# K's projection ahead of W_O's product, and V's evacuation ahead of the half's first exponential

### Which function is being tuned?

```python
# x is 8 x 512 x 128 (rows b, positions c, embedding e), 16 heads of 64
x = x + attn_a(_layernorm(x), W_K, W_Q, W_V, W_O)
x = x + ffn(_layernorm(x), ...)
x = x + attn_b(_layernorm(x), ...)
x = x + ffn(_layernorm(x), ...)

# attn_a
k = jnp.einsum('ahe,bce->bach', W_K, x)
q = jnp.einsum('ahe,bce->bach', W_Q, x)
v = jnp.einsum('ahe,bce->bach', W_V, x)
scores = jnp.einsum('bach,baCh->bacC', k, q)
mask = jnp.tril(jnp.ones((seq, seq), dtype=scores.dtype))
masked = jnp.tril(scores) - 10000000000.0 * (1.0 - mask)
attn = jax.nn.softmax(masked / np.sqrt(d_head), axis=-1)
z = jnp.einsum('bach,bacC->baCh', v, attn)
z_flat = z.transpose(0, 2, 1, 3).reshape(b, seq, -1)
out = jnp.einsum('ef,bcf->bce', W_O, z_flat)
```

### What was edited?

On TensorE the projection of K is issued in front of W_O's product instead of behind it. On ScalarE the evacuation of V is issued in front of the first exponential of the even half instead of behind it; the evacuation of Q stays behind the first and that of K behind the fourth exponential.

```diff
@@ TensorE, row(b, u), n even @@
                                 project_Q(*here)
+                                project_K(*here)
                                 if g >= 2:
                                     out_of(b, g - 2)
                                 elif not first:
                                     out_of(b - 1, PAIRS + g - 2)
-                                project_K(*here)
                                 continue
@@ ScalarE, row(b, u) @@
                             ahead_too = g < PAIRS - 1 or not last
+                            if n % 2 == 0 and ahead_too:
+                                quarter, part = (g + 1) // 2, (g + 1) % 2
+                                if quarter < NT:
+                                    evac_V(b, quarter, part)
+                                else:
+                                    evac_V(b + 1, 0, part)
                             for k, (which, a) in enumerate(ORDER):
                                 t = AT[which]
                                 act.wait_ge(masked, START + b * 64 + 4 * n + k + 1)
                                 mine = prob[:, n % 4, a, columns_of(n, which)]
                                 nc.scalar.activation(mine, mine, ACT.Exp, scale=-1.0, bias=negmax[:, n % 4, t, a:a + 1],
                                                      accum_out=rowsum[:, n % 4, t, a:a + 1]).then_inc(prob_ready, 1)
-                                if n % 2 == 0 and ahead_too and k == 0:
-                                    quarter, part = (g + 1) // 2, (g + 1) % 2
-                                    if quarter < NT:
-                                        evac_V(b, quarter, part)
-                                    else:
-                                        evac_V(b + 1, 0, part)
                                 if n % 2 == 0 and ahead_too and k % 3 == 0:
                                     evac = (evac_Q, evac_K)[k // 3]
```

### What does the profiler show before the change?

The page is one execution under the profiler, slowest core; times in us unless marked ns, Lnnn a source line. Parts: engine busy times, 40 slices in busy tenths (PEclk is TensorE's granted clock), DMA queues, the critical chain, the costliest instruction groups (busy, mean ns, idle before and its releaser), DMA issues. The chain is left out here.

```text
span 1463.8 us, 27388 instructions
## 1 busy us (share of the span) xinstructions
PE 1256.1 (86%) x7791; PEld 924.3 (63%) x7791; DVE 943.4 (64%) x3783; ACT 787.5 (54%) x2355; POOL 528.8 (36%) x735
## 2 busy tenths in 40 slices
PE   6999999999999985999938999999948775199991
PEld 5666666666666653888726777777725443188880
DVE  6778888878788863344337888888736655133445
ACT  5888888878888861333314555555523322033330
POOL 2121324232332325344412333333225666434441
PEclk9999999999999997999958999999979897599995
DMA  9000000000000002222210000000000000222225
GB/s 299 14 1 2 10 9 13 7 12 9 9 9 9 12 5 63 56 62 63 66 50 30 15 15 16 1 1 1 1 0 14 24 25 28 63 57 66 63 62 185
DMA packets 54414, 52.93 MB, mean 36 GB/s; under 512 B 7309, under 2 KB 43066, under 8 KB 54298
## 3 DMA queue, kind: packets, MB, share of 16 engines
q1 hardware_dynamic: 39584, 30.98, 7.6%
q0 software_dynamic: 8896, 17.84, 3.7%
q10 hardware_dynamic: 5818, 2.73, 0.7%
HBM read 29.48 MB, written 22.05 MB: 35 GB/s over the span
## 5 line engine op out<-in xcount | busy, mean ns | idle before, releaser
L1293 ACT ACTIVATE prob<-prob,negmax 128x512 f32<-128x512 f32 (+3 forms) x512 | 283.1, 556 | 80.9 <-DVE negmax L1390 76.3
L1390 DVE CUSTOM_DVE_ANT_0 prob<-bank,mask 128x512 f32<-128x512 f32 (+3 forms) x512 | 232.2, 481 | 60.8 <-PE bank L1107 59.7
L1465 POOL TENSOR_TENSOR Vs<-Vh_sb,rinv 128x256 f32<-128x256 f32 x128 | 78.1, 610 | 368.0 <-ACT Vh_sb L1272 210.7
L995 POOL DMA_INDIRECT expert_out<-f_x_yb,f_x_to x142 | 136.1, 958 | 195.9 <-DVE f_x_yb L981 163.2
L1124 PE MATMUL bank<-prob,Vs 128*64 128x512 f32 (+3 forms) x1024 | 151.9, 439 | 1.7 <-DVE zT_lo L1362 1.7
L629 POOL DMA_INDIRECT expert_in<-f_xn,f_slot x128 | 127.4, 995 | 35.9 <-issue 31.3
L919 PE MATMUL bank<-f_x_xbT,W_sb 128*128 128x256 f32 x568 | 138.1, 387 | 1.3 <-DVE f_x_xbT L955 1.3
L979 DVE CAST f_x_to<-f_x_this_to 128x1 int32<-128x1 f32 x142 | 21.8, 154 | 160.0 <-PE bank L927 109.3
L941 ACT ACTIVATE f_x_hid<-bank,cols 128x256 f32<-128x256 f32 x144 | 58.0, 475 | 122.9 <-PE bank L919 122.9
L941 ACT ACTIVATE prob<-bank,cols 128x256 f32<-128x256 f32 x140 | 57.3, 474 | 108.0 <-PE bank L919 108.0
L919 PEld LDWEIGHTS bank<-f_x_xbT,W_sb 128*128 128x128 f32 x568 | 104.7, 194 | 13.8 <-DVE f_x_xbT L955 2.1
(11 more groups left out here) (258 smaller groups left out, 3195.8 us busy)
## 6 DMA issues: line engine op xcount, KB each, us to landing
f_x_xb<-expert_in SPq DMA_DIRECT2D x73, 130.0 KB
b_crows<-expert_out SPq DMA_DIRECT2D x16, 256.0 KB, 2.7
c_crows<-expert_out SPq DMA_DIRECT2D x16, 256.0 KB, 4.0
expert_out<-f_x_yb,f_x_to POOLq DMA_INDIRECT x142, 2.5
x_sb<-in_L_attn_a_x_dram SPq DMA_DIRECT2D x8, 256.0 KB, 5.9
W_sb<-in_L_ffn_W_dram SPq DMA_DIRECT2D x1, 2048.0 KB, 9.6
expert_in<-f_xn,f_slot POOLq DMA_INDIRECT x128
out_dram<-x_sb ACTq DMA_DIRECT2D x8, 256.0 KB, 4.2
```

Source lines behind the costliest of these rows:

```text
L995: pool.indirect_dma_start(yg, bass.IndirectOffsetOnAxis(ap=self.to[:, t:t + 1], axis=0), self.yb[:, t, :], None).then_inc(self.stored[t], 16)
L1293: nc.scalar.activation(mine, mine, ACT.Exp, scale=-1.0, bias=negmax[:, n % 4, t, a:a + 1], accum_out=rowsum[:, n % 4, t, a:a + 1]).then_in ...
L1390: nc.vector.tensor_tensor_reduce(out=prob[:, n % 4, a, columns_of(n, which)], in0=bankS[which][a][:, 0:width[i]], in1=mask[:, T - width[i] ...
L1465: nc.gpsimd.tensor_tensor(Vs[:, m % 4, :, :].rearrange("p t (a d) -> p t a d", a=2), V_sb[:, quarter % 2, small:big + 1:big - small, pair] ...
```

### How fast was the old version?

| | before |
|---|---|
| median of 3 runs | 1466.49 us (1466.15 to 1471.6) |
| the profiled execution | 1465.56 us, span 1463.8 us |
| TensorE busy, whole span | 1256.1 us (86%) |
| VectorE busy, whole span | 943.4 us (64%) |
| ScalarE busy, whole span | 787.5 us (54%) |
| TensorE, 240 to 310 us | 69.00 of 70.00 us, granted clock 1.00 |
| ScalarE, 240 to 310 us | 59.08 of 70.00 us |
| VectorE, 240 to 310 us | 57.37 of 70.00 us |

### Did it help?

About level: a run takes 0.22% more time than it did.

Over 40 runs each the kernel took 1470.34 us after the change (1467.62 to 1477.87) and 1466.87 us before (1464.56 to 1474.47): ratio 1.0022, 95% interval 1.0014 to 1.003. The profiled execution took 1471.79 us, span 1470.0 us. From the first to the last of 61 regular pairs (start of Q's last product) the stage took 492.57 us against 487.88 us before: 4.7 us more, so the difference lies in the attention stage.

The account below looks back on a forecast made before the run. The prediction took TensorE to bound the first attention stage. It summed 23 us lost in new gaps and 9 us gained from vanished waits to 14 us slower, later stages unchanged: 1481 us, range 1472 to 1489.

Parts of the forecast that it names:

- the term of 57 pairs x 0.4 us: TensorE between Q's and K's products: a new gap of about 0.4 us in 57 of 63 pairs, 23 us lost.
- The gain of 9 us: W_O's product, issued 0.7 us later, no longer waits for zT_lo: 6.5 us of waits, about 9 us issue to issue.
- From TensorE to ScalarE: Hand-over from V's last product to ScalarE's copy of V: 0.20 us, as from head 0's scores to VectorE.
- From ScalarE back to TensorE: Hand-over from the end of V's evacuation to K's start on TensorE: at most 0.18 us.
- the later exponentials cost nothing: ScalarE: the exponential behind V moves back, but idle time in each pair lets ScalarE follow TensorE's slip.
- The other way out: Short hand-overs or V complete early: K follows Q with under 0.1 us of gap, removed waits win, about 1462 us.

### Why was the prediction wrong in size and right in direction?

**The direction held, and the mechanism for its larger part.** The forecast was 1481 us, in a range of 1472 to 1489, with a chance of 0.82 for slower by over 0.5%; measured were 1470.34 us, slower by 0.22%, for which it had given 0.13. Its reasoning was that putting K's projection in front of W_O's product uncovers ScalarE's copy of V, which shares K's bank, and opens a pause on TensorE, the engine that sets the pace. The trace after shows the weight load of K waiting for V's copy in 52 pairs, 22.0 us in all against 4.0 before. With the two halves of the change made only in the two pairs of each row in which W_O's product had waited for zT_lo, the kernel became 5.4 us faster (ratio 0.9963) and every other pair kept its length; with the whole change it became 3 us slower (1.0022). So the main cause of the slowdown is what the six other pairs of each row lose, 0.18 to 0.31 us each and 1.55 us together, by the pause between Q's and K's products, which costs 0.25 us, and by ScalarE's later operands; it exceeds the 1.0 us that the two waiting pairs win. Three kernels split it. With both moves in the two pairs only, the attention stage took 481.35 us (487.88 before). With V's copy advanced in the six other pairs too it took 486.53 us, and with K's projection moved there too, which is the whole change, 492.57 us. Of the 11.2 us lost in the six pairs, taken in this order, 5.2 come with ScalarE's order and 6.0 with TensorE's.

**The step that failed: the term of 57 pairs x 0.4 us.** The pause with all it brings is 0.25 us (Q's last product to the next scores 1.97 us against 1.72), in 54 pairs: 14 us, not 23. The count was 3 too high: the first two pairs have no product of W_O to move K past, and in the first row, too, the pair with new activations for Q shows next to no gap (K 0.28 us behind Q's last product, where 0.23 is none). The gain of 9 us was about right: the excess over 1.72 us of the pairs that had waited for zT_lo is 7 x 0.48 + 7 x 0.80 = 9.0 us, and with the smaller excess of seven other pairs 9.8. Loss less gain is 3.9 us between Q's last product and the next scores, summed over the timelines; the stage grew by 4.7, and the other 0.8 fall elsewhere in the pairs. So nearly the whole miss is in this term, and it comes from two hand-overs.

- From TensorE to ScalarE the forecast took 0.20 us. It had been read from a masking instruction of VectorE, which has a semaphore increment between its wait and itself; the copy of V has none. The copy of V started 0.04 us after V's end. With one such increment put in front of V's copy, it started after 0.16 us, and the kernel went from ratio 1.0022 to 1.0082. The right number stood in the trace of before. ScalarE's own copies of Q, zT and z, where they had waited for a product (once each), began 0.03 to 0.05 us after its end, and so did instructions of VectorE without an increment. Here Q's last product and its copy, then a product of the router and VectorE's reading of it:

```profile
29.56 0.63 PE L414 MATMUL bank<-a_xnT_hi,A_lo 128*128 128x512 f32 x1
...
30.22 0.60 ACT L1261 ACTIVATE Q_hi<-bank 128x512 fp32r<-128x512 f32 x1 [0.30 <-PE bank L414]
...
261.08 1.06 PE L501 MATMUL bank<-Wr_sb,f_xnT 128*128 128x8 f32 x8
262.18 0.19 DVE L511 TENSOR_TENSOR f_logit<-bank,br_sb 128x32 f32<-128x32 f32 x1 [1.10 <-PE bank L501]
```

- From ScalarE back to TensorE it took 0.13 to 0.18 us, an upper bound from a product that had not waited. It was 0.05 us.
- Together these made K 0.16 us late where 0.4 were forecast. Against this the forecast left out that the first product after the pause holds the next one back by 0.11 us more than in a stream (0.34 us against 0.23), which makes the 0.25.

**What the forecast put at nothing.** It said that the later exponentials cost nothing, since ScalarE has idle time. With V's evacuation moved alone, TensorE's order untouched, the kernel was 5 us slower (1.0035, interval 1.0018 to 1.0053): Q's copy comes later, VectorE waits 0.46 us instead of 0.16 for it, and where it then has router or statistics work in its program K_lo is late for the next scores (two of the six ordinary pairs of a row); in a third, Q's product waits 0.60 us instead of 0.30 for the next row's activations. These three lengthen by 0.2 to 0.3 us. In the whole change these losses don't add to the pause: those three pairs are 0.27 to 0.31 us longer, the other three, in which ScalarE's order alone costs nothing, 0.18 to 0.26 us. After the whole change TensorE no longer waits for K_lo: no such wait is left in its trace, and K_lo is there when it comes, behind the pause in front of K. So the pause in front of K is the wait that shows in all six; but ScalarE's order alone already accounts for 4.5 of the stage's us (492.34 against 487.88), so taking away the pause only would not have given all of the loss back. An order of TensorE without the pause that left no other cost wasn't found: with V's projection in front of the small scores the pause was gone, but 0.40 us per pair were lost where products on 64 and on 128 rows alternate (ratio 1.0068).

**The other way out** that the prediction named, K following Q with under 0.1 us of pause, did not come, but lay nearer than it seemed: the pause itself was 0.16 us.

### What carries over to other kernels?

In a loop whose repetitions wait for different things, apply a new order only where the wait is that it removes, not in all repetitions: here the same two moves gave 0.9963 in two pairs of eight and 1.0022 in all. Read a hand-over from a row whose program has the same instructions between wait and work, since a forecast of a pause is the small difference of two such sums. Idle time of an engine on average is no licence to delay it: ask whose operand is late, and what the receiver does next in its own program.

### What did the runs show of the hardware?

- A semaphore increment between a wait and the work it guards cost ScalarE 0.12 us of start (0.04 to 0.16 us after the product's end). VectorE's mask in the rows before, which has one, starts 0.20 us after its product's end, its other readers of PSUM 0.04 us; on VectorE the increment was not tested by itself.
- Alternating between products on 64 rows and on 128 rows cost TensorE about 0.2 us at each seam, half of it in front and half behind, with no wait that the profile shows. The Trainium skill, TensorEngine Tiling (Array Packing), section Key Properties, states that changing the tiling mode drains TensorE; the 0.40 us for two additional seams in each pair of the kernel with V's projection between the scores agree.
- TensorE's busy time grew by 4.5 us in 492 while it did less in them. A product is entered with 0.40 us where the next follows after 0.23, so pauses of up to 0.17 us leave no idle time in the profile, and the new pause was 0.16 us; the longer waits for zT_lo that had counted as idle were gone.
